# A graph layer and a sparse expert layer on one core: the first 16 slot tiles loaded by the scalar engine's queue instead of the sync engine's

## The chip, the cores and the metric

The kernel runs on one core of one Trainium2 chip. The metric is the device time of one execution in microseconds (us). Before the change it is 534.68 us, the median of 3 runs (534.58 to 535.22).

A core has five engines that run at the same time and wait for each other by semaphores: PE (TensorE, matmuls), DVE (VectorE), ACT (ScalarE), POOL (GpSimd) and SP (SyncE, which only issues transfers here). Each engine has a sequencer that works through its own program in order: instructions of the engine itself, and instructions that only the sequencer executes (reading a register, register arithmetic, issuing a transfer, waiting for a semaphore).

## What is computed

The input holds 8192 tokens of width 128, in 128 graphs of 64 nodes. Two layers follow each other, both with a residual sum:

```python
# graph layer, on x normalised (layernorm)
neighbor_sum = jnp.einsum('bnm,bmd->bnd', adjacency, x)
agg = epsilon * x + neighbor_sum
h = jnp.einsum('bnd,dh->bnh', agg, W1) + b1
h = jax.nn.silu(_rmsnorm(h, rms_weight))
out = jnp.einsum('bnh,hd->bnd', h, W2) + b2
...
# expert layer, on the sum normalised (layernorm): 8 experts, the best 2 of each token
gate_logits = xf @ Wg + bg
top_w, top_i = jax.lax.top_k(gate_logits, TOP_K)
top_w = jax.nn.softmax(top_w, axis=-1)
for e in range(E):
    h = jax.nn.gelu(xf @ W1[e] + b1[e], approximate=False)
    out = out + w_dense[:, e:e + 1] * (h @ W2[e] + b2[e])
```

The hidden width is 512 in both layers.

## The kernel before

The program of each engine is written out by hand, with its semaphores. The work has two stages.

**Token stage.** The tokens go through in 16 groups of 512 (`G = 16`, group 0 to 15), one step of each engine's loop a group, with the parts of several groups interleaved. For group g PE computes the aggregation, the first layer in four chunks (`first_layer`, L510, each 128 x 512), and the second layer (`second_layer`, L524) that sums over the four chunks. ACT turns each chunk into `hidden` (`silu`, L657); the first of the four also waits until the second layer of the group before is done. PE keeps the chunks in three banks, so the fourth chunk waits until the first silu has freed its bank. DVE adds the bias and takes mean and variance (`second_norm`, `var` at L781), computes the gate's scores and the two best experts (`chosen`, L805), and ACT the gate's weight (`tanh`, L662). PE counts with small matmuls how many earlier tokens chose each expert (`prefix`, L533 to L538), DVE makes a row number of it (`place_rows`, L814 to L828), and POOL writes each token's row (`payload`, 133 numbers: token, weights, mean, inverse deviation, the row itself) to that place in `dispatched_rows` in memory (`dispatch`, L389): 8 transfers a group, 4 for the token's best expert, 4 for its second. POOL also takes the power -0.5 of the variances (L375), in the same queue.

In each step s the parts belong to different groups. PE's step 15 has the two layers of group 15 and, behind them, the ranks (`prefix`) of group 14, which wait for `chosen` of group 14. ACT's step s has the four silus of group s and then `tanh` of group s - 1. On DVE the rows of group 14 are the last thing of its loop; `second_norm`, scores and rows of group 15 are put between the first tiles of the expert stage.

**Expert stage.** The rows lie sorted by expert and are taken in tiles of 128 (a slot tile): 71 tiles for the best experts and 71 for the second. A tile is loaded to one of 16 places of `slot_rows` (`RING = 16`), normed on DVE (`norm_slots`, L971), turned on PE (L592), copied on ACT (L691), sent through the expert's two layers (L599, gelu on ACT at L697, L614), finished on DVE (L977, L984) and written to the output by POOL (`write_tile`, L398 for the first 71, L401, which adds to the output, for the others). Tile 16 takes tile 0's place, so its load waits until POOL's write of tile 0 has landed (`added`).

The first 40 tiles (`EARLY`) hold rows of the first 12 groups only. Their table (which expert, which row: `early_expert`, `early_row`) is made by DVE at the end of its step 12 (`early_table`), and they may be loaded once the dispatches of those groups have landed (`early_dispatched`).

**The loads, in the kernel before.** All slot tiles are loaded by SP. `load_slots` reads the row's number from `early_row` to a register (`row_of`, L269), adds it to an address and issues the transfer (L319, 66.5 KB). The first 16 loads are spread by waits: 0 to 5 for points of PE's last steps, 6 to 15 each for the norm of tile i - 6:

```python
for i in range(RING):
    if i < 4:
        sp.wait_ge((h_done, h_done, prefix_done, l2_done)[i], ...)
    elif i < 6:
        sp.wait_ge(h_done, (C * (G - 1) + 1, C * G)[i - 4])
    else:
        sp.wait_ge(slots_normed, i - 5)
    load_slots(i)
```

Behind them on SP come the loads of tiles 16 to 39, and between these the transfers that fill each expert's last rows (`pad`, L312).

Of the kernel before, what the change touches and what calls it, by code (L numbers as in the profile page):

```python
# [16 lines left out]
JT = 4  # L17
GROUP = JT * P
SLOTS = 128
TOP_K = 2  # L20
RING = 16
# [4 lines left out]
EARLY_GROUPS = 12  # L26
# [20 lines left out]
def moe_gnn(nc, x, x_t, adj_t, epsilon, g_w1, g_b1, vectors, g_w2, g_b2, f_wg, f_bg, f_w1, f_w2, f_b2, out):  # L47
# [4 lines left out]
    C = H // P  # L52
    G = T // GROUP
# [17 lines left out]
    with ExitStack() as ctx:  # L71
        def sb(name, shape, dt=F32):
            return ctx.enter_context(nc.sbuf_tensor(name, shape, dt))

        def sem(name):
            return ctx.enter_context(nc.semaphore(name))

        rows = [nc.dram_tensor(f"dispatched_rows{k}", (DUMMY + SLOTS, WID), F32).ap() for k in range(TOP_K)]
# [87 lines left out]
        slot_rows = sb("slot_rows", [P, RING, WID])  # L166
# [9 lines left out]
        MS, PR, TO = 0, 64, 192  # L176

        LAST_GATE, LAST_RANKS = 2, 4
        TURN_BANK, Y_BANK, FH_BANKS = 5, X2_BANK, 3

        x_loaded = [sem(f"x_loaded{g}") for g in range(G)]
# [26 lines left out]
        h_done = sem("h_done")  # L208
        hidden_ready = sem("hidden_ready")
        l2_done = sem("l2_done")  # L210
# [8 lines left out]
        prefix_done = sem("prefix_done")  # L219
# [3 lines left out]
        early_dispatched = sem("early_dispatched")  # L223
# [5 lines left out]
        early_table_ready = sem("early_table_ready")  # L229
        tables_ready = sem("tables_ready")  # L230
        slots_loaded = [sem(f"slots_loaded{r}") for r in range(RING)]
        slots_normed = sem("slots_normed")
# [8 lines left out]
        added = [sem(f"added{r}") for r in range(RING)]  # L241

        def live(g):
            return 0 <= g < G

        def after(engine, semaphore, value):
            if value >= 1:
                engine.wait_ge(semaphore, value)

        def cols(g):  # L250
            return slice(g * JT, (g + 1) * JT)
# [10 lines left out]
        def row_of(engine, i):  # L262
            if i < EARLY:
                place = early_row[i:i + 1, 0:1]
            elif i < TILES:
                place = row_tab[i - EARLY:i - EARLY + 1, 0:1]
            else:
                place = row_tab[i - TILES:i - TILES + 1, 1:2]
            return engine.value_load(place, min_val=0, max_val=DUMMY)  # L269
# [4 lines left out]
        def _(sp):  # L274
# [38 lines left out]

            def load_slots(i):
                r = i % RING
                if i >= RING:
                    sp.wait_ge(added[r], 16 * (i // RING))
                first = row_of(sp, i)
                sp.dma_start(slot_rows[:, r, :],  # L319
                             rows[i // TILES][bass.ds(first, SLOTS), :]).then_inc(slots_loaded[r], 16)  # L320


            sp.wait_ge(early_table_ready, 1)
            sp.wait_ge(early_dispatched, 16 * JT * EARLY_GROUPS)
            for i in range(RING):
                if i < 4:
                    sp.wait_ge((h_done, h_done, prefix_done, l2_done)[i],
                               (C * (G - 2) + 1, C * (G - 1), G - 2, G - 1)[i])
                elif i < 6:
                    sp.wait_ge(h_done, (C * (G - 1) + 1, C * G)[i - 4])  # L330
                else:
                    sp.wait_ge(slots_normed, i - 5)
                load_slots(i)
            sp.wait_ge(ends_ready, 1)
            for i in range(RING, EARLY):
                load_slots(i)
# [296 lines left out]
        def _(act):  # L633
# [9 lines left out]
            def turn_w1():  # L643
                act.wait_ge(setup_pe, 2)
                act.copy(spare[:, 3 * H:4 * H], ps[:, 1, :]).then_inc(setup_act, 1)
                act.wait_ge(setup_pe, 3)
                act.activation(quad[:], ps[:, 2, 0:P], ACT.Copy, scale=1.0 / H).then_inc(setup_act, 1)
# [5 lines left out]
            def silu(s, c):  # L653
                act.wait_ge(h_done, C * s + c + 1)
                if c == 0:
                    after(act, l2_done, s)
                act.activation(hidden[:, c, :], ps[:, (C * s + c) % H_BANKS, :], ACT.Silu,  # L657
                               scale=vec_cols[:, GRW + c:GRW + c + 1]).then_inc(hidden_ready, 1)

            def tanh(g):  # L660
                act.wait_ge(gap_ready, g + 1)
                act.activation(half_tanh[:, cols(g)], gap[:, cols(g)], ACT.Tanh, scale=0.5).then_inc(tanh_ready, 1)  # L662

            def copy_agg(g):

                act.wait_ge(agg_done, g + 1)
                after(act, agg_r_ready, g - 2)
                act.activation(agg[:, g % 3, :], ps[:, AGG_BANK, :], ACT.Identity,  # L668
                               bias=ones[:, 0:1]).then_inc(agg_copied, 1)
# [3 lines left out]
            for s in range(-3, G):  # L673
                if s == -2:
                    turn_w1()
                if live(s):
                    if s == 0:
                        act.wait_ge(setup_dve, 5)
                    for c in range(C):
                        silu(s, c)  # L680
                if s == -2:
                    turn_w2()
                if live(s - 1):
                    tanh(s - 1)
                if live(s + 3):
                    copy_agg(s + 3)

            def copy_slots(i):
                act.wait_ge(slots_turned, i + 1)
# [368 lines left out]
```

## Time and profile before

| what | value |
|---|---|
| median of 3 runs | 534.68 us |
| the profiled execution, its time | 532.68 us |
| its span, first to last instruction | 530.8 us |
| mean granted clock of TensorE | 0.971 |
| busy: PE, POOL, DVE, ACT | 90%, 68%, 67%, 49% of the span |

The trace's times count from the start of the span. The token stage ends and the expert stage begins at about 230 us. "PEclk" is the granted share of TensorE's full clock of 2.4 GHz; 0.50 is 1.2 GHz. In a row of a timeline the brackets hold how long the engine had stood idle before the instruction and what ended that.

### The profile page before, as it was taken

What the parts mean: (1) busy time and instruction counts of PE and PEld (TensorE: products, weight loads), DVE (VectorE), ACT (ScalarE), POOL (GpSimd) and SP (SyncE); (2) the same over time, 40 slices, a digit from 0 to 9 for tenths busy, and PEclk for the clock granted to TensorE, in tenths of its full rate; (3) what the DMA queues carried; (4) which work ended last, traced back from release to release, by engine and by line L of the source; (5) the groups of instructions that cost most, each with busy time, mean ns of one, the idle gap of its engine ahead of it and who ended that gap; (6) DMA issues with size and microseconds to landing.
All of it is one profiled execution on the core that took longest, in us unless ns stands there. A gap on an engine that the chain in (4) does not pass through costs nothing. (4 is left out here: it accounts for less than half of the span.)

```text
span 530.8 us, 14004 instructions
## 1 busy us (share of the span) xinstructions
PE 479.6 (90%) x3693; PEld 425.7 (80%) x3693; DVE 355.2 (67%) x1486; ACT 261.6 (49%) x812; POOL 362.9 (68%) x334
## 2 busy tenths in 40 slices
PE   3697899999999998957979899999999999999993
PEld 2573677777777776757878899999999999999992
DVE  6748887666666665567745566666666766677762
ACT  2132222222233321335646667777777777777771
POOL 2423468888888887787777455555558888888886
PEclk9888999999999998979989999999999999999997
DMA  7990112222222211323134333222225555555541
GB/s 247 373 295 23 31 57 72 78 72 76 68 74 70 78 47 37 83 66 81 59 97 109 92 90 93 70 68 69 69 38 71 69 71 73 71 71 75 64 37 11
DMA packets 54576, 45.01 MB, mean 85 GB/s; under 512 B 9521, under 2 KB 46039, under 8 KB 54502
## 3 DMA queue, kind: packets, MB, share of 16 engines
q1 hardware_dynamic: 36480, 26.11, 18.5%
q0 software_dynamic: 16592, 17.13, 16.8%
q10 hardware_dynamic: 1430, 0.88, 0.5%
q8 instruction: 34, 0.56, 0.4%
q14 instruction: 40, 0.33, 0.2%
HBM read 25.75 MB, written 19.25 MB: 85 GB/s over the span
## 5 line engine op out<-in xcount | busy, mean ns | idle before, releaser
L697 ACT ACTIVATE gelu_t<-ps,block_w 128x128 f32<-128x128 f32 x568 | 162.3, 368 | 47.6 <-PE ps L599 47.4
L599 PE MATMUL ps<-slot_t,block_w 128*128 128x128 f32 x1136 | 153.9, 279 | 10.1 <-ACT slot_t L691 5.9
L389 POOL DMA_INDIRECT dispatched_rows<-payload,row_idx x128 | 127.4, 995 | 36.5 <-issue 33.8
L599 PEld LDWEIGHTS ps<-slot_t,block_w 128*128 128x128 f32 x1136 | 140.5, 195 | 13.9 <-ACT slot_t L691 7.8
L614 PE MATMUL ps<-experts,gelu_t 128*128 x1136 | 151.2, 276 | 0.2
L614 PEld LDWEIGHTS ps<-experts,gelu_t 128*128 128x128 f32 x1136 | 139.0, 193 | 0.6 <-issue 0.6
L401 POOL DMA_INDIRECT out_y<-y_out,slot_rows x71 | 112.7, 1588 | 24.4 <-issue 24.4
L398 POOL DMA_INDIRECT out_y<-y_out,slot_rows x71 | 70.6, 994 | 55.7 <-DVE y_out L984 49.9
L977 DVE TENSOR_TENSOR y_bias<-ps,block_w 128x128 f32<-128x128 f32 x142 | 41.4, 291 | 70.9 <-PE ps L614 69.5
L965 DVE COPY block_w<-experts 128x644 f32 x142 | 71.3, 502 | 1.3 <-issue 1.2
L524 PE MATMUL ps<-w2e,hidden 128*128 128x136 f32 x512 | 68.6, 283 | 0.0
L971 DVE TENSOR_SCALAR slot_n<-slot_rows 128x128 f32<-128x128 f32 x142 | 56.9, 403 | 16.8 <-DMA slot_rows<-dispatched_rows 16.6
L524 PEld LDWEIGHTS ps<-w2e,hidden 128*128 128x128 f32 x512 | 64.4, 194 | 0.0
L510 PE MATMUL ps<-agg_r,w1b 128*128 128x512 f32 x128 | 62.7, 616 | 0.0
L657 ACT ACTIVATE hidden<-ps,vec_cols 128x512 f32<-128x512 f32 x64 | 44.0, 687 | 36.5 <-PE ps L510 36.5
L691 ACT COPY slot_t<-ps 128x128 f32<-128x128 f32 x142 | 37.6, 265 | 40.5 <-PE ps L592 39.2
L668 ACT ACTIVATE agg<-ps,ones 128x512 f32<-128x512 f32 x16 | 11.0, 687 | 72.6 <-PE ps L480 68.7
L370 POOL TENSOR_TENSOR rstd<-var,neg_half 128x4 f32<-128x4 f32 x16 | 16.9, 1058 | 40.6 <-DVE var L725 40.6
L592 PE MATMUL ps<-ident,slot_n 128*128 128x128 f32 x142 | 39.2, 277 | 4.2 <-DVE slot_n L971 4.2
L510 PEld LDWEIGHTS ps<-agg_r,w1b 128*128 128x128 f32 x128 | 23.1, 200 | 17.4 <-issue 17.4
L987 DVE TENSOR_SCALAR y_out<-y_bias,slot_rows 128x128 f32<-128x128 f32 x71 | 31.9, 449 | 2.5
L662 ACT ACTIVATE half_tanh<-gap 128x4 f32<-128x4 f32 x16 | 3.3, 206 | 51.3 <-DVE gap L799 51.3
(135 smaller groups left out, 451.4 us busy)
## 6 DMA issues: line engine op xcount, KB each, us to landing
slot_rows<-dispatched_rows SPq DMA_DIRECT2D x142, 66.5 KB, 2.0
xs<-in_x SPq DMA_DIRECT2D x16, 256.0 KB, 8.3
xs_t<-in_x_t SPq DMA_DIRECT2D x16, 256.0 KB, 2.9
experts<-in_f_w SPq DMA_DIRECT2D x16, 256.0 KB, 5.2
out_y<-y_out,slot_rows POOLq DMA_INDIRECT x142, 2.9
adj_in<-in_adj_t SPq DMA_DIRECT2D x16, 128.0 KB, 5.1
dispatched_rows<-payload,row_idx POOLq DMA_INDIRECT x128, 2.4
dispatched_rows<-pad_rows SPq DMA_DIRECT2D x18, 66.5 KB
```

Of the source, the lines that this page charges most:

```text
L389: pool.indirect_dma_start(rows[k], bass.IndirectOffsetOnAxis(row_idx[:, g, j * TOP_K + k:j * TOP_K + k + 1], 0), payload[:, g * JT + j, 0: ...
L398: pool.indirect_dma_start(out, token, y_out[:, r, :], None, bounds_check=T - 1, oob_is_err=False).then_inc(added[r], 16)
L401: pool.indirect_dma_start(out, token, y_out[:, r, :], None, bounds_check=T - 1, oob_is_err=False, compute_op=ALU.add).then_inc(added[r], 16)
L510: pe.matmul(bank(n % H_BANKS, 0, GROUP), w1b[:, c * P:(c + 1) * P], agg_r[:, s % 2, :], start=True, stop=True).then_inc(h_done, 1)
L524: mm = pe.matmul(x2_part(j), hidden[:, c, j * P:(j + 1) * P], w2e[:, c, :], start=False, stop=(c == C - 1))
L599: mm = pe.matmul(bank((2 * i + c // 2) % FH_BANKS, c % 2 * SLOTS, SLOTS), block_w[:, i % BLOCKS, c * P:(c + 1) * P], slot_t[:, i % 2, :], ...
L614: mm = pe.matmul(bank(Y_BANK + i % 2, 0, P), gelu_t[:, i % 2, c, :], experts[:, bass.ds(at + (OW2 + c * P), P)], start=(c == 0), stop=(c = ...
L657: act.activation(hidden[:, c, :], ps[:, (C * s + c) % H_BANKS, :], ACT.Silu, scale=vec_cols[:, GRW + c:GRW + c + 1]).then_inc(hidden_ready, 1)
L697: act.activation(gelu_t[:, i % 2, c, :], ps[:, (2 * i + c // 2) % FH_BANKS, c % 2 * SLOTS:(c % 2 + 1) * SLOTS], ACT.Gelu, bias=block_w[:, ...
L965: dve.tensor_copy(block_w[:, i % BLOCKS, :], experts[:, bass.ds(at, OW2)]).then_inc(block_ready, 1)
L971: dve.tensor_scalar(slot_n[:, i % (AHEAD + 1), :], row[:, X2:WID], row[:, MEAN:MEAN + 1], row[:, RSTD:RSTD + 1], ALU.subtract, ALU.mult).t ...
L977: dve.tensor_tensor(y_bias[:, i % 2, :], ps[:, Y_BANK + i % 2, 0:P], block_w[:, i % BLOCKS, OB2:OB2 + P], ALU.add).then_inc(y_chain, 1)
```

## The change

The first 16 slot tiles are loaded by ACT. Loads 0 to 5 stand at the end of ACT's step 14, behind `tanh` of group 13; loads 6 to 9 stand one behind each of the four silus of group 15; loads 10 to 15 stand behind `tanh` of group 14, ahead of the first slot copy. SP's first slot load is that of tile 16. All waits that spread the loads are gone; the two waits for the table and the early dispatches stand ahead of load 0 on ACT.

```diff
--- before.py
+++ after.py
@@ -176,6 +176,8 @@
         MS, PR, TO = 0, 64, 192
 
         LAST_GATE, LAST_RANKS = 2, 4
+
+        FIRST_LOADS = 6
         TURN_BANK, Y_BANK, FH_BANKS = 5, X2_BANK, 3
 
         x_loaded = [sem(f"x_loaded{g}") for g in range(G)]
@@ -313,24 +315,11 @@
 
             def load_slots(i):
                 r = i % RING
-                if i >= RING:
-                    sp.wait_ge(added[r], 16 * (i // RING))
+                sp.wait_ge(added[r], 16 * (i // RING))
                 first = row_of(sp, i)
                 sp.dma_start(slot_rows[:, r, :],
                              rows[i // TILES][bass.ds(first, SLOTS), :]).then_inc(slots_loaded[r], 16)
 
-
-            sp.wait_ge(early_table_ready, 1)
-            sp.wait_ge(early_dispatched, 16 * JT * EARLY_GROUPS)
-            for i in range(RING):
-                if i < 4:
-                    sp.wait_ge((h_done, h_done, prefix_done, l2_done)[i],
-                               (C * (G - 2) + 1, C * (G - 1), G - 2, G - 1)[i])
-                elif i < 6:
-                    sp.wait_ge(h_done, (C * (G - 1) + 1, C * G)[i - 4])
-                else:
-                    sp.wait_ge(slots_normed, i - 5)
-                load_slots(i)
             sp.wait_ge(ends_ready, 1)
             for i in range(RING, EARLY):
                 load_slots(i)
@@ -661,6 +650,10 @@
                 act.wait_ge(gap_ready, g + 1)
                 act.activation(half_tanh[:, cols(g)], gap[:, cols(g)], ACT.Tanh, scale=0.5).then_inc(tanh_ready, 1)
 
+            def load_slots(i):
+                first = row_of(act, i)
+                act.dma_start(slot_rows[:, i, :], rows[0][bass.ds(first, SLOTS), :]).then_inc(slots_loaded[i], 16)
+
             def copy_agg(g):
 
                 act.wait_ge(agg_done, g + 1)
@@ -678,12 +671,22 @@
                         act.wait_ge(setup_dve, 5)
                     for c in range(C):
                         silu(s, c)
+                        if s == G - 1:
+                            load_slots(FIRST_LOADS + c)
                 if s == -2:
                     turn_w2()
                 if live(s - 1):
                     tanh(s - 1)
                 if live(s + 3):
                     copy_agg(s + 3)
+                if s == G - 2:
+                    act.wait_ge(early_table_ready, 1)
+                    act.wait_ge(early_dispatched, 16 * JT * EARLY_GROUPS)
+                    for i in range(FIRST_LOADS):
+                        load_slots(i)
+
+            for i in range(FIRST_LOADS + C, RING):
+                load_slots(i)
 
             def copy_slots(i):
                 act.wait_ge(slots_turned, i + 1)
```

ACT's program at the end of the token stage. Before: `tanh` of group 13, the four silus of group 15, `tanh` of group 14, the first slot copies.

```order
L662 ACTIVATE half_tanh<-gap 128x4 [waits gap_ready]
L657 ACTIVATE hidden<-ps,vec_cols 128x512 [waits l2_done,h_done]
L657 ACTIVATE hidden<-ps,vec_cols 128x512 [waits h_done] x3
L662 ACTIVATE half_tanh<-gap 128x4 [waits gap_ready]
L691 COPY slot_t<-ps 128x128 [waits slots_turned] x2
L697 ACT_TABLE_LOAD
```

Now, from the same `tanh` of group 13 (its line is L651 here) to the end of load 0; the last four rows follow five more times, without the waits, before the first silu of group 15:

```order
L651 ACTIVATE half_tanh<-gap 128x4 [waits gap_ready]
L271 TENSOR_LOAD early_row [waits early_dispatched,early_table_ready]
L271 ISA x2
L655 ISA
L655 DMA slot_rows<-dispatched_rows 128x133
```

And now from the first silu of group 15 (L646 here) to the second; the same five rows, silu and load, follow each other four times:

```order
L646 ACTIVATE hidden<-ps,vec_cols 128x512 [waits l2_done,h_done]
L271 TENSOR_LOAD early_row
L271 ISA x2
L655 ISA
L655 DMA slot_rows<-dispatched_rows 128x133
L646 ACTIVATE hidden<-ps,vec_cols 128x512 [waits h_done]
```

A load is a register read, three register instructions and the transfer. ACT has no such instructions in the token stage before; now it has 16 loads, 10 of them ahead of the last `tanh` of its loop.

SP's program, from the transfers of the token stage's end on. Before, the first load, and the second with its own wait:

```order
L309 DMA dispatched_rows<-pad_rows 128x133
L269 TENSOR_LOAD early_row [waits h_done,early_dispatched,early_table_ready]
L269 ISA x2
L319 ISA
L319 DMA slot_rows<-dispatched_rows 128x133
L269 TENSOR_LOAD early_row [waits h_done]
```

Now the first load is that of tile 16, which waits for the write of tile 0:

```order
L311 DMA dispatched_rows<-pad_rows 128x133
L271 TENSOR_LOAD early_row [waits added0,ends_ready]
L271 ISA x2
L320 ISA
L320 DMA slot_rows<-dispatched_rows 128x133
L313 TENSOR_LOAD region_end
```

Sixteen loads have left SP's queue, and with them the waits of SP for PE and DVE in this stretch. The programs of PE, DVE and POOL are the same in both kernels.

## Rows read from the trace of the kernel before

**Rows 1.** The page: the chain that ended last, and norms of slots.
```profile
POOL out_y L401 13%; POOLq L71 1%; DMA out_y<-y_out,slot_rows 0%; POOLq L437 0%; POOLq L401 0%; POOLq L395 0%
...
L971 DVE TENSOR_SCALAR slot_n<-slot_rows 128x128 f32<-128x128 f32 x142 | 56.9, 403 | 16.8 <-DMA slot_rows<-dispatched_rows 16.6
```
**Rows 2.** Timeline of ACT: start us, us, engine, line, operation [idle before <-releaser].
```profile
217.05 0.21 ACT L662 ACTIVATE half_tanh<-gap 128x4 f32<-128x4 f32 x1 [1.74 <-DVE gap L799]
220.40 0.69 ACT L657 ACTIVATE hidden<-ps,vec_cols 128x512 f32<-128x512 f32 x1 [3.15 <-PE ps L510]
...
222.98 0.69 ACT L657 ACTIVATE hidden<-ps,vec_cols 128x512 f32<-128x512 f32 x1 [0.17 <-PE ps L510]
228.19 0.20 ACT L662 ACTIVATE half_tanh<-gap 128x4 f32<-128x4 f32 x1 [4.52 <-DVE gap L799]
233.71 0.48 ACT L691 COPY slot_t<-ps 128x128 f32<-128x128 f32 x2 [5.32 <-PE ps L592]
```
**Rows 3.** Timeline of PE.
```profile
202.12 1.10 PE L487 MATMUL ps<-agg,quad 128*128 128x512 f32 x2 [2.47 <-DVE agg_r L762]
...
203.74 3.47 PE L524 MATMUL ps<-w2e,hidden 128*128 128x136 f32 x16
...
219.26 3.68 PE L510 MATMUL ps<-agg_r,w1b 128*128 128x512 f32 x8
...
223.24 2.02 PE L524 MATMUL ps<-w2e,hidden 128*128 128x136 f32 x16
...
226.48 1.09 PE L524 MATMUL ps<-w2e,hidden 128*128 128x136 f32 x8
228.68 0.20 PE L533 MATMUL ps<-chosen,before 128*128 128x64 bf16 x1 [1.11 <-DVE chosen L805]
...
233.22 0.66 PE L592 MATMUL ps<-ident,slot_n 128*128 128x128 f32 x2 [4.18 <-DVE slot_n L971]
...
270.26 1.13 PE L599 MATMUL ps<-slot_t,block_w 128*128 128x128 f32 x8 [3.18 <-issue]
```
**Rows 4.** Timeline of DVE.
```profile
229.08 0.22 DVE L814 TENSOR_TENSOR row_cand<-ps,next_row 128x64 f32<-128x64 f32 x1 [0.46 <-PE ps L538]
...
232.73 1.12 DVE L971 TENSOR_SCALAR slot_n<-slot_rows 128x128 f32<-128x128 f32 x4 [0.17 <-issue]
...
235.90 0.17 DVE L781 TENSOR_SCALAR var<-payload 128x4 f32<-128x4 f32 x1
...
248.34 0.17 DVE L828 CAST row_idx<-row_f 128x8 int32<-128x8 f32 x1
```
**Rows 5.** Timeline of POOL.
```profile
236.87 1.04 POOL L375 TENSOR_TENSOR payload<-var,neg_half 128x4 f32<-128x4 f32 x1
...
248.78 0.96 POOL L389 DMA_INDIRECT dispatched_rows<-payload,row_idx  x1 [0.74 <-DVE row_idx L828]
```
**Rows 6.** Sequencers, by line: ns min/median/max, first and last start us.
```profile
L269 SPq TENSOR_LOAD <-early_row x2: 272/370/467, 213.2 to 214.6; - x2
...
L269 SPq TENSOR_LOAD <-early_row x5: 270/272/275, 233.1 to 237.6; - x5
L269 SPq FUSED_REGOPS  x5: 152/152/152, 233.4 to 237.9; - x5
...
L319 SPq DMA_DIRECT2D slot_rows<-dispatched_rows x4: 338/338/338, 233.8 to 237.2; - x4
...
1.17 0.46 ACTq L635 DMA_DIRECT2D block_w<-in_g_w  x1
```
**Rows 7.** DVE at slot 16: its timeline, and its register read (265.5 to 270.05).
```profile
269.41 0.35 DVE L971 TENSOR_SCALAR slot_n<-slot_rows 128x128 f32<-128x128 f32 x1 [3.62 <-DMA slot_rows<-dispatched_rows]
...
L260 DVEq TENSOR_LOAD <-early_expert x1: 314/314/314, 269.5 to 269.5; - x1
```
**Rows 8.** PE, PEld, DVE, ACT, POOL busy (instructions), PEclk, DMA share, GB/s.
```profile
204.00:206.00 2.00, 2.00 (x10) 2.00 (x10) 1.27 (x13) 0.21 (x1) 1.65 (x2) 0.50 0.21 68
```
**Rows 9.** SP's waits: line, waited for, us in total, times, longest.
```profile
SPq L317 <- DMA out_y<-y_out,slot_rows: 14.8, 2, 14.0
```

## The prediction

> **What bounds the kernel now.** I read the page first, then the lists of waits, then each engine's timeline around the point where the token stage hands over to the expert stage (200 to 270 us). The page's chain that ended last is POOL's adding output writes, 13% of the span, which belong to the last 71 tiles alone [rows 1]; so for this change the question is what sets the start of the expert stage. ACT is idle there most of the time: it starts tanh of group 13 at 217.05, then nothing until the first silu of group 15 at 220.40; the fourth silu ends at 222.98 + 0.69 = 223.67; tanh of group 14 comes at 228.19, the first slot copy at 233.71 [rows 2]. PE runs the first layer of group 15 from 219.26, its second layer from 223.24 to 226.48 + 1.09 = 227.57, waits 1.11 for `chosen`, starts the rank matmuls at 228.68, and then stands 4.18 until the first slot tile is normed [rows 3]. DVE takes the ranks at 229.08, norms four slots from 232.73 without a wait for a load, and has group 15's variance at 235.90 + 0.17 and its rows at 248.34 + 0.17 [rows 4]. POOL takes that variance at 236.87, as soon as it is free, and waits 0.74 for those rows [rows 5]. So POOL is behind DVE, DVE behind PE's last second layer, and that layer behind ACT's four silus: nothing in this chain has more than about 1.1 us to spare.
>
> **What is removed.** SP loses 16 loads. Nobody waited for them: all slot waits of the page (16.8 us) [rows 1] lie after the first 16 tiles, the first and longest ending at 269.41 [rows 7]. SP itself stood 14.0 us for the first output write before its next load [rows 9]. I cost the removal at nothing; if SP's loads had been late, DVE's norms at 232.73 would show it.
>
> **What is added, one load.** A load is a register read from `early_row`, register work and a DMA issue. On SP five such steps stand back to back: the reads start from 233.1 to 237.6, so 4.46 / 4 = 1.115 us a step, and the first one after a long wait took 213.2 to 214.6, 1.4 us [rows 6]. The trace has no such step on ACT. Lower bound: the main parts alone, 0.27 + 0.15 + 0.34 = 0.76 us [rows 6]. Upper bound: ACT's own DMA issue at the kernel's start took 0.46 where SP's takes 0.34 [rows 6], so 1.115 + 0.12 = 1.235. I take SP's 1.115 and 1.4, the same instructions in the same order.
> The Trainium skill, "DMA: Bandwidth & Descriptors", section Latency and other measured facts, puts the floor of a `tensor_load` at about 600 ns; this trace's row has 272 ns, and the measurement decides. By the page's figure a step would be an estimated 1.44 us and the result about 540.5.
>
> **Where ACT's sequencer stands.** Does a load step run while an ACT instruction ahead of it still waits for a semaphore? On DVE the trace shows the order: the norm of slot 16 waits 3.62 us for its load and starts at 269.41, and the register read behind it in the program, whose own data had long been there, starts at 269.5, not at 265.5 [rows 7]. So I let ACT's steps begin when the instruction ahead of them has started, and let them overlap its run.
>
> **The sum.** The waits of the six early loads are met: SP passed the same waits at 213.2 [rows 6]. ACT starts them at 217.1 behind tanh 13: 1.4 + 5 x 1.115 = 6.98, done at 224.08. The first silu of group 15 moves from 220.40 to 224.1, **3.7 us** late. Each of the next three has one load between it and the one before: 1.14 us apart, not 0.86. Starts 224.1, 225.24, 226.38, 227.52; the last ends at 228.21 instead of 223.67.
> PE's second layer needs that last silu at its fourth chunk. Its 16 passes start 0.116 apart from 223.24 [rows 3], so the seventh, the first that reads chunk 3, ran at 223.94; it now runs at 228.25, 4.31 later. From there to the layer's end PE has 227.57 - 223.94 = 3.63 us of work: end at 231.88. Of the shift 1.11 was a wait for `chosen`, so the rank matmuls start at 231.9 instead of 228.68: **+3.2**.
> DVE's ranks move from 229.08 to 232.3, the norms and tile 0 with them. ACT's last six loads start behind tanh 14 (now 227.52 + 1.14 = 228.66) and end at 228.7 + 6.7 = 235.4; the first slot copy is wanted at 233.71 + 3.2 = 236.9, so they stay hidden with 1.5 to spare. Without that cover each step would cost its 1.1 us.
> POOL: the variance comes at 236.07 + 3.2 = 239.3, POOL is free at 236.84, so it stands 2.4 us; the remaining 0.8 it loses at the rows of group 15, where it waits already (0.74, of which about 0.3 is issue) [rows 5]. Its dispatches, its first output write, SP's load of slot 16 and every tile after that move by the same 3.2. I find no slack behind it: DVE's and PE's waits at slot 16 are for POOL, which is equally late.
> **Clock.** After a wait of 2.47 us PE's granted clock was 0.50, that is 1.2 GHz (204 to 206) [rows 8], and 16 passes of the second layer took 3.47 instead of 2.02 [rows 3], 1.45 us more. In the changed kernel PE has nothing from about 222.0, when the third chunk of the first layer is through (the fourth needs the bank that the first silu frees), to 224.85: 2.8 us, a little more than 2.47. Bounds: nothing, and 3.63 x (3.47 / 2.02 - 1) = 2.6 us for the whole rest of the layer at 1.2 GHz. I take 0.5, a third of the row's 1.45, since PE will spend most of such a stretch waiting for silus anyway.
> Sum: +3.7. The profiled execution took 532.68 (span 530.8 and 1.9 around it), 2.0 (0.4%) under the median of 534.68; 536.4 against the profile is **538.4** against the median.
>
> **Rivals.**
> *A, not slower: the sequencer goes ahead.* If ACT hands tanh 13 to a queue and reads on, the six loads run from 213.2, when their data is there, to 220.2, before the first silu at 220.40; the next four end at 224.7 with the last silu started about 223.6, 0.6 late, inside PE's 1.11; the last six end at 231.4, before 233.71. Time 534.7, no change. It decides if ACT's first load starts before 217.05. Against it: [rows 7]; for it: those are DVE's rows, not ACT's. The Trainium skill, "Perfetto Trace Analysis", section Per-instruction lifecycle (DVE / Act engine instruction), says this: an instruction goes into a wait queue and the sequencer is then ready to fetch the next. By that rule the result is 534.7; the trace's norm of slot 16 does not agree.
> *B, slower by more: ACT starts no load before the silu ahead has ended.* The silus come 1.115 + 0.69 = 1.8 apart, the last ends at 230.2, the layer's seventh pass is 6.3 late, the ranks 5.2; with the clock term 2, 541.9. For it: no ACT row. Against it: DVE's read began 0.1 us after the norm started, which runs 0.35 [rows 7].
> *C, faster: SP, free of the 16 loads, serves slot 16 sooner,* and PE's wait of 3.18 before 270.26 [rows 3] shrinks. At most 3.2 back, so 531.5 if the silus also stay hidden. Against it: SP already waited 14.0 us there [rows 9].
>
> **Numbers.** 0.2% is 1.07 us, about what a measurement of this kernel tells from no change. Forecast 0.74, A 0.12, B 0.09, C 0.05. The lower step bound, 0.76, gives: loads done at 217.1 + 1.05 + 5 x 0.76 = 221.95, silus at their old 0.86, the last over at 225.3, ranks +0.3, so 535.0; the upper, 1.235, gives ranks +4.2, and with a slow clock for the rest of the layer 541.5, of which I take 541.0. The range 535.0 to 541.0 leaves out A, most of B, and C. Slower is the forecast but for its lowest corner (0.01), and B: 0.82. Same is A and that corner: 0.13. Faster is C: 0.05.
>
> **What would show it.** ACT's loads starting right after tanh 13, about 1.1 us apart; silus of group 15 some 1.14 apart, the first near 224; PE idle some 2.8 us before the fourth chunk of the first layer; ranks on DVE near 232.3; POOL standing over 2 us for group 15's variance; everything from POOL's first output write on later by the same amount. I am wrong if the first load starts before tanh 13, if the steps on ACT are far from 1.1 us, if PE's layer ends before 229, or if POOL's first output write has not moved with DVE.

## The result and the profile after

Over 17 executions of each kernel on the same chip the median is 537.19 us after (535.38 to 541.19) and 534.28 before: the ratio is 1.006, with a 95% interval of 1.0041 to 1.0078. That is 3.2 us slower (2.2 to 4.2). The profiled execution took 536.76, its span is 534.0, against 532.68 and 530.8 before.

The whole profiled execution runs a little behind the one before ahead of the change already: tanh of group 13 starts at 217.59, not 217.05, 0.54 later. So all distances below are counted from that tanh. The yardstick is the start of the ranks on DVE: before, 229.08 - 217.05 = 12.03 us behind it [rows 2, 4].

ACT's timeline after, in the columns start, duration, engine, line, operation, idle time before and its releaser. ACTq is ACT's sequencer; its row spans the issuing of the loads, from the start of the first issue to the end of the last, not the time until the data lands:

```profile
217.59 0.20 ACT L651 ACTIVATE half_tanh<-gap 128x4 f32<-128x4 f32 x1 [1.74 <-DVE gap L802]
218.55 5.70 ACTq L655 DMA_DIRECT2D slot_rows<-dispatched_rows  x6
224.35 0.69 ACT L646 ACTIVATE hidden<-ps,vec_cols 128x512 f32<-128x512 f32 x1 [6.56 <-issue]
225.04 0.34 ACTq L655 DMA_DIRECT2D slot_rows<-dispatched_rows  x1
225.43 0.69 ACT L646 ACTIVATE hidden<-ps,vec_cols 128x512 f32<-128x512 f32 x1 [0.39 <-issue]
...
227.93 0.69 ACT L646 ACTIVATE hidden<-ps,vec_cols 128x512 f32<-128x512 f32 x1 [0.71 <-issue]
...
229.02 0.20 ACT L651 ACTIVATE half_tanh<-gap 128x4 f32<-128x4 f32 x1 [0.41 <-DVE gap L802]
229.71 5.63 ACTq L655 DMA_DIRECT2D slot_rows<-dispatched_rows  x6
237.49 0.55 ACT L694 COPY slot_t<-ps 128x128 f32<-128x128 f32 x2 [8.27 <-PE ps L581]
```

Six loads now fill the gap between tanh 13 and the first silu of group 15. Before, ACT stood 3.15 us there and PE ended it [rows 2]; now it stands 6.56 and "issue" ends it: nothing that the profile shows was missing, ACT's own sequencer was busy. The first silu is 6.76 us behind tanh 13 instead of 3.35, the last ends 11.03 behind it instead of 6.62, 4.41 later. The last six loads end at 229.71 + 5.63 = 235.34, ahead of the slot copy at 237.49, and that one waits for PE.

The register reads by line, from 217 to 225 us: how many, ns min/median/max, first and last start.

```profile
L271 ACTq TENSOR_LOAD <-early_row x7: 279/282/468, 217.6 to 224.4; - x7
```

The first read starts with tanh 13, the seventh at 224.4, just behind the start of the first silu at 224.35 and not behind its end at 225.04.

PE's timeline after, same columns:

```profile
219.80 2.82 PE L499 MATMUL ps<-agg_r,w1b 128*128 128x512 f32 x6
225.09 1.12 PE L499 MATMUL ps<-agg_r,w1b 128*128 128x512 f32 x2 [2.47 <-ACT hidden L646]
...
226.52 1.25 PE L513 MATMUL ps<-w2e,hidden 128*128 128x136 f32 x6
228.67 1.43 PE L513 MATMUL ps<-w2e,hidden 128*128 128x136 f32 x10 [0.90 <-ACT hidden L646]
...
232.25 0.19 PE L522 MATMUL ps<-chosen,before 128*128 128x64 bf16 x1
...
237.01 0.73 PE L581 MATMUL ps<-ident,slot_n 128*128 128x128 f32 x2 [4.41 <-DVE slot_n L974]
```

Before, the first layer ran as one row of 8 and the second layer's 16 passes as one row [rows 3]. Now each is cut by a wait for ACT: the fourth chunk of the first layer stands 2.47 us for the first silu, the seventh pass of the second layer 0.90 us for the last. The rank matmul at 232.25 has no bracket any more: the 1.11 us of wait for `chosen` [rows 3] is used up.

DVE's, and then POOL's timeline after:

```profile
232.63 0.23 DVE L817 TENSOR_TENSOR row_cand<-ps,next_row 128x64 f32<-128x64 f32 x1 [3.47 <-PE ps L527]
...
236.51 1.11 DVE L974 TENSOR_SCALAR slot_n<-slot_rows 128x128 f32<-128x128 f32 x4 [0.16 <-issue]
...
239.68 0.17 DVE L784 TENSOR_SCALAR var<-payload 128x4 f32<-128x4 f32 x1
```
```profile
239.94 1.07 POOL L364 TENSOR_TENSOR payload<-var,neg_half 128x4 f32<-128x4 f32 x1 [2.77 <-DVE var L784]
...
252.85 0.96 POOL L378 DMA_INDIRECT dispatched_rows<-payload,row_idx  x1 [1.68 <-DVE row_idx L831]
...
268.50 1.00 POOL L387 DMA_INDIRECT out_y<-y_out,slot_rows  x1 [0.31 <-issue]
```

The ranks stand 15.04 us behind tanh 13 instead of 12.03: +3.0. POOL now waits 2.77 us for group 15's variance, where it waited for nothing, and 1.68 for its rows, where it waited 0.74 [rows 5]. Its first output write moves from 264.43 to 268.50, 4.1 later. From tile 36 on each tile is 3.2 us later than before, and the span ends 3.2 later, the 0.54 from ahead of the change included. The page has the same chain at the end (POOL's adding output writes, 12% of the span) and fewer waits of DVE for slots, 13.1 us in place of 16.8 [rows 1], which gave nothing back:

```profile
L974 DVE TENSOR_SCALAR slot_n<-slot_rows 128x128 f32<-128x128 f32 x142 | 56.6, 401 | 13.1 <-DMA slot_rows<-dispatched_rows 12.9
```

The granted clock of PE stayed at full speed through the disputed stretch (columns as in [rows 8]):

```profile
224.00:226.00 2.00, 0.91 (x2) 0.49 (x3) 0.00 (x0) 1.26 (x2) 1.69 (x2) 1.00 0.62 134
226.00:228.00 2.00, 1.65 (x11) 1.18 (x9) 0.77 (x7) 0.87 (x3) 1.78 (x3) 1.00 0.53 101
```

### The profile page after: what moved, and what is told of

The parts are those of the page before. It is cut to its first block and busy times, and to the rows that moved or that the text cites. A ratio compares the mean times of both kernels' runs of the same rounds, so it can differ in the third digit from the quotient of the medians.

```text
span 534.0 us, 14006 instructions
## 1 busy us (share of the span) xinstructions
PE 480.2 (90%) x3693; PEld 425.7 (80%) x3693; DVE 354.2 (66%) x1486; ACT 261.7 (49%) x812; POOL 362.9 (68%) x334
## 5 line engine op out<-in xcount | busy, mean ns | idle before, releaser
L588 PEld LDWEIGHTS ps<-slot_t,block_w 128*128 128x128 f32 x1136 | 140.7, 195 | 13.1 <-issue 6.8
L974 DVE TENSOR_SCALAR slot_n<-slot_rows 128x128 f32<-128x128 f32 x142 | 56.6, 401 | 13.1 <-DMA slot_rows<-dispatched_rows 12.9
L646 ACT ACTIVATE hidden<-ps,vec_cols 128x512 f32<-128x512 f32 x64 | 44.0, 687 | 41.3 <-PE ps L499 33.6
L990 DVE TENSOR_SCALAR y_out<-y_bias,slot_rows 128x128 f32<-128x128 f32 x71 | 30.8, 434 | 2.5
L987 DVE SCALAR_TENSOR_TENSOR y_out<-y_bias,slot_rows 128x128 f32<-128x128 f32 x71 | 25.1, 354 | 2.5
```

Source lines behind the costliest of these rows:

```text
L588: mm = pe.matmul(bank((2 * i + c // 2) % FH_BANKS, c % 2 * SLOTS, SLOTS), block_w[:, i % BLOCKS, c * P:(c + 1) * P], slot_t[:, i % 2, :], ...
L974: dve.tensor_scalar(slot_n[:, i % (AHEAD + 1), :], row[:, X2:WID], row[:, MEAN:MEAN + 1], row[:, RSTD:RSTD + 1], ALU.subtract, ALU.mult).t ...
```

## The experiments

Line numbers shift by a few between kernels; the operations' names tell which is which. This table gathers the yardsticks from each kernel's timelines. "Clock" is the granted clock behind PE's wait ahead of the fourth chunk.

| kernel | first silu behind tanh 13 | PE's wait, fourth chunk | clock | ranks behind tanh 13 | span |
|---|---|---|---|---|---|
| before | 3.35 | none | 1.00 | 12.03 | 530.8 |
| after | 6.76 | 2.47 | 1.00 | 15.04 | 534.0 |
| after, second profile (e8) | 6.72 | 3.37 | 0.50 | 15.16 | 534.8 |
| after, third profile (e9) | 6.75 | 3.38 | 0.50 | 15.20 | 534.3 |
| before again (e0) | 3.36 | none | 1.00 | 12.03 | 531.8 |
| SP at once (e1) | 3.36 | none | 1.00 | 12.03 | 531.0 |
| reads only (e2) | 3.58 | none | 1.00 | 12.04 | 531.5 |
| loads in idle places (e3) | 2.41 | none | 1.00 | 12.03 | 530.6 |
| three first (e4) | 3.63 | 0.28 | 1.00 | 12.03 | 534.6 |
| six only (e5) | 6.70 | 2.41 | 0.50 | 15.09 | 536.0 |
| six only again (e10) | 6.74 | 3.40 | 1.00 | 13.46 | 532.4 |
| between silus only (e6) | 3.49 | none | 1.00 | 12.03 | 532.3 |
| eight first (e7) | 8.88 | 4.58 | 0.50 | 18.51 | 539.0 |

PE does not stand at a fixed distance from tanh 13. In e3, e4, e8, e9 and e10 that tanh had waited 2.65 to 2.69 us for DVE, in the others 1.73 or 1.74: PE was 0.9 us further ahead there. That is why the first silu can come 2.41 behind tanh 13 in e3, and why PE's wait is 3.4 in e8, e9 and e10 where it is 2.4 to 2.5 in the first profile and in e5. The ranks are not moved by it, as a PE that is ahead waits that much longer for `chosen` (2.05 us in e3, not 1.11). What goes with the 0.9 us stands in the last section.

### Are early transfers in a burst the cause? SP issues the 16 loads back to back

The diff is against the kernel before: no wait spreads the loads, all else stays on SP.

```diff
             for i in range(RING):
-                if i < 4:
-                    sp.wait_ge((h_done, h_done, prefix_done, l2_done)[i],
...
-                else:
-                    sp.wait_ge(slots_normed, i - 5)
                 load_slots(i)
```

> SP keeps the 16 loads, but issues them back to back as soon as the early dispatches have landed (213.2), without the waits that spread them. Theory T (the cost is the time of ACT's sequencer ahead of and between the silus of group 15): nothing on the path moves; silus 0.86 apart from about 220.4, ranks on DVE near 229.1, time that of before, ratio 1.000 (0.998 to 1.002). Rival X (the cost is that 16 transfers come early and in a burst among POOL's dispatches, or that the spreading waits are gone): as slow as the change, ratio about 1.006.

Measured: 534.17 against 533.22, ratio 1.002 (0.9993 to 1.0047). SP's queue, then DVE's ranks:

```profile
214.77 17.24 SPq L319 DMA_DIRECT2D slot_rows<-dispatched_rows  x16
```
```profile
229.44 0.22 DVE L807 TENSOR_TENSOR row_cand<-ps,next_row 128x64 f32<-128x64 f32 x1 [0.46 <-PE ps L531]
```

The 16 transfers leave in one row of 17.24 us, most of it inside the token stage, and the ranks stand where they did, 12.03 behind tanh 13 at 217.41. Neither the early transfers nor the missing spread explains the loss.

### Register reads alone on ACT

Against the kernel before: SP keeps its loads, and ACT reads the same 16 numbers at the places where the change has its loads, with no transfer behind them. The numbers are not used.

```diff
+            def read_row(i):
+                row_of(act, i)
...
                         silu(s, c)
+                        if s == G - 1:
+                            read_row(6 + c)
...
+                if s == G - 2:
...
+                    for i in range(6):
+                        read_row(i)
+
+            for i in range(10, RING):
+                read_row(i)
```

> The kernel before, with SP's 16 loads as they were; ACT reads the 16 registers at the places where the changed kernel loads (6 ahead of the silus of group 15, one behind each, 6 behind tanh of group 14), and issues no transfer. In the changed trace a step without the address and the transfer is about 0.54 us (the first 0.75). T: 0.75 + 5 x 0.54 = 3.45 from 217.1, first silu at 220.5 (+0.1), silus still 0.86 apart, ranks unmoved, ratio 1.000 (0.998 to 1.002): half a step fits into ACT's gap of 3.15, a whole one does not. Rival R (a register read among ACT's instructions holds it longer than its own row shows): first silu past 222, ratio over 1.003.

Measured: 533.46, ratio 0.9994 (0.9972 to 1.0016). The first silu, on ACT:

```profile
221.19 1.33 ACT L657 ACTIVATE hidden<-ps,vec_cols 128x512 f32<-128x512 f32 x2 [3.37 <-PE ps L510]
```

It comes 0.23 us later than before, and PE's spare time covers that. Six reads fit the old gap of 3.35 us between tanh 13 and the silu but for those 0.23; six whole steps, each with its address and its transfer, take until 6.76.

### Fourteen loads on ACT, in its idle places

Against the changed kernel: two loads before tanh 13, two behind it, none between the silus, five behind the fourth silu, five behind tanh 14; SP issues the last two.

```diff
-                        if s == G - 1:
-                            load_slots(FIRST_LOADS + c)
                 if s == -2:
                     turn_w2()
+                if s == G - 2:
...
+                    for i in range(0, 2):
+                        load_slots(i)
+                if s == G - 1:
+                    for i in range(4, 9):
+                        load_slots(i)
                 if live(s - 1):
                     tanh(s - 1)
...
+                if s == G - 2:
+                    for i in range(2, 4):
+                        load_slots(i)
+
+            for i in range(9, 14):
+                load_slots(i)
```

> ACT issues 14 of the 16 loads, but where it stands idle: two behind the last silu of group 14, two behind tanh 13, none between the silus of group 15, five behind the last of them, five behind tanh 14; SP issues loads 14 and 15 when the early dispatches have landed. T, with 1.05 us a step and 1.28 for the first: loads 0 and 1 end at 216.96, ahead of tanh 13 (217.05); 2 and 3 at 219.2, ahead of the first silu (220.40); 4 to 8 at 228.3, tanh 14 0.1 late; 9 to 13 at 233.6, ahead of the first slot copy (233.71). Nothing moves, ratio 1.000 (0.998 to 1.003). Rival X (transfers from ACT's queue, or their early burst, cost): ratio about 1.006, as nearly all of them are there. If the sequencer went ahead of a waiting tanh, loads 2 and 3 would be issued before tanh 13 starts.

Measured: 534.08, ratio 0.9994 (0.9968 to 1.0021). ACT's timeline:

```profile
214.88 1.43 ACTq L663 DMA_DIRECT2D slot_rows<-dispatched_rows  x2
217.30 0.20 ACT L659 ACTIVATE half_tanh<-gap 128x4 f32<-128x4 f32 x1 [2.68 <-DVE gap L814]
218.08 1.39 ACTq L663 DMA_DIRECT2D slot_rows<-dispatched_rows  x2
219.71 0.69 ACT L654 ACTIVATE hidden<-ps,vec_cols 128x512 f32<-128x512 f32 x1 [2.21 <-PE ps L507]
```

Nearly as many loads on the same engine cost nothing, so it is the place that costs. The rows also settle the order of the sequencer: loads 0 and 1 go out at 214.88, so their data was there; loads 2 and 3 need nothing more, yet they follow only when tanh 13 has started at 217.30, after 2.68 us of waiting for DVE.

### The six loads ahead of the silus alone

Against the kernel before: loads 0 to 5 move to ACT, behind tanh 13; SP keeps 6 to 15 with their waits.

```diff
-            for i in range(RING):
...
+            for i in range(6, RING):
+                sp.wait_ge(slots_normed, i - 5)
                 load_slots(i)
...
+                if s == G - 2:
+                    act.wait_ge(early_table_ready, 1)
+                    act.wait_ge(early_dispatched, 16 * JT * EARLY_GROUPS)
+                    for i in range(6):
+                        load_slots(i)
```

> Only loads 0 to 5 go to ACT, behind tanh 13 as in the change; 6 to 15 stay on SP with their waits for the norms. Theory T, with the step as measured in the changed trace (the first silu 6.76 us behind tanh 13): first silu of group 15 at 223.8 (+3.4), the others 0.86 apart again, the last over at 227.1, the seventh pass of the second layer 3.2 late, less PE's old wait of 1.1: ranks +2.1, everything behind them too, ratio about 1.004 (1.002 to 1.006). If the loads between the silus made the delay: ratio 1.000.

Measured: 535.8 against 533.89, ratio 1.0028 (1.0007 to 1.0049), +1.5 us (0.4 to 2.6). The profiled execution took 537.76, the longest of the twelve. Its PE:

```profile
225.77 1.12 PE L502 MATMUL ps<-agg_r,w1b 128*128 128x512 f32 x2 [2.41 <-ACT hidden L649]
...
227.32 3.56 PE L516 MATMUL ps<-w2e,hidden 128*128 128x136 f32 x16
...
233.03 0.19 PE L525 MATMUL ps<-chosen,before 128*128 128x64 bf16 x1
```

Behind a wait of 2.41 us sixteen passes took 3.56 us, not 2.02 [rows 3]: this time the clock had fallen. From the fourth chunk to the rank matmul PE needed 233.03 - 225.77 = 7.26 us. The same kernel was profiled a second time:

> The kernel with loads 0 to 5 alone on ACT once more, word for word. In its first profile a wait of PE of 2.41 us ahead of the fourth chunk was followed by a clock of 0.50 (sixteen passes of the second layer 3.56 us) and the ranks came 15.09 us behind tanh 13 on DVE. Theory 1: the clock may stay at 1.00 here; then sixteen passes take 2.0 us and the ranks come about 14.1 us behind tanh 13 (12.03 before plus the 2.1 expected without a fall). Theory 2: 0.50 again, sixteen passes near 3.5 us, ranks about 15.1 us behind tanh 13.

That execution took 534.32. Its PE:

```profile
225.37 1.12 PE L502 MATMUL ps<-agg_r,w1b 128*128 128x512 f32 x2 [3.40 <-ACT hidden L649]
...
226.79 2.02 PE L516 MATMUL ps<-w2e,hidden 128*128 128x136 f32 x16
...
230.96 0.19 PE L525 MATMUL ps<-chosen,before 128*128 128x64 bf16 x1
```

A longer wait, 3.40 us, since PE was 0.9 us further ahead, and no fall: 2.02 for the sixteen passes and 230.96 - 225.37 = 5.59 to the rank matmul. So the fall cost 7.26 - 5.59 = 1.67 us here. It belongs to an execution, not to the kernel: the first theory of the expectation holds. My size for the case without a fall, 14.1, was 0.6 too high (13.46 measured), and the same +2.1 stood in the expectation for the first profile, where +3.1 came with a fall. What counts is the fourth chunk, and it had about 0.9 us to spare in the first profile of before: it ran near 222.0, the first silu that frees its bank ended at 220.40 + 0.69 = 221.09 [rows 2, 3]. So the first silu's delay of 3.4 became 2.5 on PE, and 1.4 behind the 1.11 of the wait for `chosen`.

### The four loads between the silus alone

Against the kernel before: loads 6 to 9 move to ACT, one behind each silu; SP keeps the other twelve with their waits.

```diff
...
                         silu(s, c)
+                        if s == G - 1:
+                            load_slots(6 + c)
...
```

> Only loads 6 to 9 go to ACT, one behind each silu of group 15; 0 to 5 and 10 to 15 stay on SP with their waits. T: first silu on time, then 1.08 apart, the last 0.66 late; the seventh pass had 0.27 to spare, so the layer ends 0.4 late, inside PE's wait of 1.1: ranks unmoved, ratio 1.000 (0.998 to 1.002). Six loads alone give +2.1, four between them alone nothing, both +3.0, since the wait of 1.1 can be used up once only. If the loads between the silus made the delay: ratio 1.003 or more.

Measured: 534.04, ratio 0.9983 (0.9958 to 1.0008). PE, then DVE:

```profile
226.07 1.43 PE L525 MATMUL ps<-w2e,hidden 128*128 128x136 f32 x10 [0.60 <-ACT hidden L658]
...
229.96 0.20 PE L534 MATMUL ps<-chosen,before 128*128 128x64 bf16 x1
```
```profile
230.36 0.22 DVE L824 TENSOR_TENSOR row_cand<-ps,next_row 128x64 f32<-128x64 f32 x1 [0.46 <-PE ps L539]
```

PE does wait for the last silu, 0.60 us, and the layer ends later, but the rank matmul then finds `chosen` ready and starts 11.63 us behind tanh 13, exactly as before (228.68 - 217.05). The four loads alone fit in the 1.11 us. With the six ahead of them there is nothing left to fit in: six alone +1.4 (without a fall), four alone 0, both +3.0.

### Three or eight loads ahead of the silus

One number of the changed kernel: `FIRST_LOADS = 3`, with nine loads then left behind tanh 14, and `FIRST_LOADS = 8`, with four left there.

```diff
-        FIRST_LOADS = 6
+        FIRST_LOADS = 3
```

> The changed kernel with FIRST_LOADS = 3: three loads ahead of the first silu of group 15, four between, nine behind tanh 14. T: the three fit (217.1 + 1.28 + 2 x 1.05 = 220.5, first silu +0.1), silus 1.09 apart, the last ends near 224.5, 0.8 late, inside PE's wait of 1.11, so the ranks stay near 229.1. But the nine loads end at 228.2 + 9.4 = 237.6, 3.9 behind the first slot copy's old start: the cover is gone, and the first tile is 3.9 late though POOL gets the variance of group 15 on time. POOL is late only at the rows of group 15, by about 3.5: ratio 1.005 to 1.007. If only the silus mattered: ratio 1.000.

Measured: 537.06 against 533.22, ratio 1.0079 (1.0054 to 1.0104), +4.2 us. ACT's timeline:

```profile
218.42 2.56 ACTq L655 DMA_DIRECT2D slot_rows<-dispatched_rows  x3
221.09 0.69 ACT L646 ACTIVATE hidden<-ps,vec_cols 128x512 f32<-128x512 f32 x1 [3.42 <-PE ps L499]
...
229.38 9.15 ACTq L655 DMA_DIRECT2D slot_rows<-dispatched_rows  x9
238.57 0.43 ACT L694 COPY slot_t<-ps 128x128 f32<-128x128 f32 x2 [9.77 <-issue]
```

The ranks do not move, but the three loads do not quite hide ahead of the first silu. They end at 218.42 + 2.56 = 220.98, and the silu starts 0.1 later, as it does behind six loads (224.25, 224.35), so they end its wait although the bracket names PE; in the kernel before it came 1.14 us behind the start of PE's first layer [rows 2, 3], here 221.09 - 218.72 = 2.37. What that costs PE, 0.28 us at the fourth chunk and 0.58 at the last silu, is taken up by its wait for `chosen`. But nine loads do not hide behind tanh 14: they last until 229.38 + 9.15 = 238.53, and the first slot copy, which came 4.63 us behind the ranks [rows 2, 4], comes 9.08 behind them (238.57 - 229.49). The loss has moved to the other cover and grown.

```diff
-        FIRST_LOADS = 6
+        FIRST_LOADS = 8
```

> The changed kernel with FIRST_LOADS = 8: eight loads ahead of the first silu, four between, four behind tanh 14. T: two steps more, 2.1 us: first silu 8.85 behind tanh 13 (225.9), last over near 229.9, ranks +4.85, ratio 1.009. PE stands some 4.5 us before its fourth chunk of the first layer instead of 2.47. Clock: 2.47 us without work left the granted clock at 1.00 in the changed kernel; a wait of 4.18 ahead of the expert stage is followed by 0.50 in both kernels. If it falls here too, the rest of the second layer is slower: another 1 to 2.6 us, ratio 1.011 to 1.014. If the loads cost only up to some number: 1.006 again.

Measured: 539.46 against 533.89, ratio 1.0087 (1.0054 to 1.012), +4.6 us (2.9 to 6.4). ACT, then PE:

```profile
218.77 7.80 ACTq L655 DMA_DIRECT2D slot_rows<-dispatched_rows  x8
226.68 0.69 ACT L646 ACTIVATE hidden<-ps,vec_cols 128x512 f32<-128x512 f32 x1 [8.67 <-issue]
...
228.12 0.69 ACT L646 ACTIVATE hidden<-ps,vec_cols 128x512 f32<-128x512 f32 x1 [0.75 <-issue]
```
```profile
227.41 2.08 PE L499 MATMUL ps<-agg_r,w1b 128*128 128x512 f32 x2 [4.58 <-ACT hidden L646]
...
230.19 3.57 PE L513 MATMUL ps<-w2e,hidden 128*128 128x136 f32 x16
```

Two more loads put the first silu 8.88 - 6.76 = 2.1 us further back: 1.06 a load. In this execution, at 540.89 the longest of its six, the clock fell as well (2.08 for two passes that took 1.12), and the ranks came 6.5 us late.

### The kernel before, and the changed kernel, profiled again

> The kernel before once more, for a second profile. In the changed kernel the shift against before falls from 4.1 to 3.2 us between tiles 15 and 36. If that stretch takes up part of a delay, this profile has the same shift against the first one ahead of it and behind it; if it is a difference between executions, the shift moves by some tenths or more there too.

Measured: 533.67, span 531.8. Tanh 13 stands at 218.05, 1.00 us later than in the first profile, the ranks 12.03 behind it, and the span ends 1.0 later: single profiles of one kernel differ by this much ahead of the change. That is why the yardsticks count from tanh 13. Behind the ranks they differ as well. POOL's rows for group 15 and its first output write in this profile:

```profile
251.05 0.96 POOL L389 DMA_INDIRECT dispatched_rows<-payload,row_idx  x1 [1.83 <-DVE row_idx L828]
...
266.85 1.00 POOL L398 DMA_INDIRECT out_y<-y_out,slot_rows  x1 [0.30 <-issue]
```

With nothing changed POOL stands 1.83 us for these rows, not 0.74 [rows 5], and its first write is 2.4 us later than in the first profile, 1.4 more than tanh 13. At tile 36 the writes are 1.7 later, at the end of the span 1.0. So this stretch can lose over a microsecond in one execution and win it back. Part of it goes with the clock: the eight matmuls of the first tile's second layer took 1.88 us here (from 238.81) and 1.06 in the first profile (from 237.63).

> The changed kernel once more, word for word, for one look at the clock. In its first profile PE stood 2.47 us before the fourth chunk of group 15's first layer and the granted clock stayed 1.00 behind it. Theory 1, the clock behind such a wait differs from execution to execution: this execution may show 0.50 in some part of the stretch from 222 to 233 us, and if it does, the ranks come on DVE later than 14.5 to 15.1 us behind tanh 13 (15.04 in the first profile) by 0.5 to 2.6 us. Rival theory 2, what ACT issues in the stretch decides it (the six and four loads of the change against the six alone of the other kernel): 1.00 again, ranks 15.0 us behind tanh 13. By both the first silu of group 15 comes 6.7 to 6.8 us behind tanh 13.

> The changed kernel a third time, for the same reason. Theory 1: 0.50 or 1.00 behind the wait, not bound to be as in the other two executions. Theory 2: 1.00 again, ranks 15.0 us behind tanh 13.

Measured: 536.58 and 536.13. PE in the second profile, and its clock there:

```profile
225.53 1.67 PE L499 MATMUL ps<-agg_r,w1b 128*128 128x512 f32 x2 [3.37 <-ACT hidden L646]
...
227.90 2.78 PE L513 MATMUL ps<-w2e,hidden 128*128 128x136 f32 x16
...
232.84 0.19 PE L522 MATMUL ps<-chosen,before 128*128 128x64 bf16 x1
```
```profile
226.00:228.00 2.00, 2.00 (x7) 1.34 (x6) 0.36 (x2) 1.24 (x2) 1.78 (x3) 0.50 0.47 114
```

Both executions fell to 0.50 where the first had kept 1.00, so theory 2 is out. The fall hardly counts in this kernel: from the fourth chunk to the rank matmul PE needs 7.31 and 7.32 us with it, 7.16 without (232.25 - 225.09). At full clock PE stood 0.90 us for the last silu; at half clock it fills that wait with slower work.

## Why the prediction came out as it did

**The place and the order of the loads: right.** ACT's first load started with tanh 13 and not before it. Rival A, the sequencer going ahead of a waiting instruction, is refuted by the reads from 217.6 on, and by loads 2 and 3 of the kernel with loads in idle places. The rule of the Trainium skill cited there, "Perfetto Trace Analysis", section Per-instruction lifecycle (DVE / Act engine instruction), does not agree with these rows, and the measurement decides. Rival B, a load only behind the end of the silu, is refuted by the seventh read at 224.4. Rival C, a gain at slot 16, did not come: DVE's waits for slots shrank by 3.7 us, and all tiles were still later.

**The price of a step: slightly too high.** I took 1.115 us from SP. On ACT six issues span 5.70 us, so (5.70 - 0.34) / 5 = 1.07; the eight give (7.80 - 0.34) / 7 = 1.07. The first silu came 3.4 us late instead of 3.7. The read itself took 0.28 us (median) in the row of reads above. The floor of about 600 ns that the Trainium skill, "DMA: Bandwidth & Descriptors", section Latency and other measured facts, gives for a `tensor_load` would have made the step longer still; the measurement decides. (By the sum's own steps that estimate of 1.44 a step comes to about 541.0, not 540.5.) The silus stood 1.08, 1.10 and 1.40 apart, where I had 1.14. The one long step holds in this profile a gap of 0.3 us between two register instructions that no row explains. It belongs to the ninth load: from the eighth issue to the ninth ACT took 1.33 to 1.50 us in all six profiles in which it issues nine or more, wherever the ninth stands (with eight first, between the first two silus: 228.12 - 226.68 = 1.44), and the loads around it mostly 1.04 to 1.14. Its cause stays open.

**From the last silu to the ranks: right.** It ended 4.41 us late, the seventh pass followed it at once, 228.67, and 3.58 us of work led to the rank matmuls (I had 3.63). The wait of 1.11 for `chosen` was paid once. The ranks came 3.0 late, where I had 3.2.

**The clock: the term that was mis-sized.** "I take 0.5, a third of the row's 1.45, since PE will spend most of such a stretch waiting for silus anyway." The reason was right and the size too large: measured 0 in the first profile, where nothing fell, and 0.15 in the two where it did. Where PE does not wait for silus, with six loads alone, the same fall costs 1.67. The row that it was taken from [rows 8] was also only one of two outcomes: the same wait ahead of the aggregation was followed by 0.50 in eight of the thirteen profiles and by 1.00 in five. The forecast was 538.4, or +3.7; measured is +3.2. Without the term the steps of the prediction give +3.2 too, in part by luck: its steps were 0.3 us too dear ahead of the first silu, the four silus stood 3.58 us apart in all and not 3.42, as it did not have the long step of the ninth load, and in the profile the ranks came 3.0 late.

**Behind the ranks: the path right, "no slack" not borne out.** POOL stood 2.77 us for the variance (I had 2.4) and 0.94 more at the rows (0.8); the first was 0 in both profiles of before, but at the rows the unchanged kernel's second profile shows as much, so these 0.94 are not shown to be the change's. The spans carry the loss on: the three profiles of the changed kernel end 3.2, 4.0 and 3.5 us later than the first of before. Less the shift of tanh 13 (0.54, 1.02, 0.42) that is 2.7, 3.0 and 3.1, of 3.0, 3.1 and 3.2 at the ranks. Counted in the same way, other profiles agree less well: with six loads alone the span ends 3.9 late for ranks 3.1 late, in its second profile 0.8 for 1.4, with eight first 7.5 for 6.5. And the second profile of before lost 1.4 us behind its ranks and had them back at the end. So "I find no slack behind it" is not shown; what the profiles show is that most of the loss stays, within about 1 us in a single one. Where the difference arises and goes among the tiles is open.

**The last six loads: hidden, as predicted.** They ended 2.1 us before the slot copy started. With nine loads there the cover breaks, and each step beyond it costs its (9.15 - 0.34) / 8 = 1.1 us, as the prediction put it.

## What to carry to other kernels

A transfer with an address read at run time is not free for the engine that issues it: here some 1.07 us of that engine's own program, in order, behind whatever instruction stands ahead of it, and SP had that time to spare while ACT had it only in certain gaps. So price the gap, not the engine: list the idle times of the issuing engine with what ended each, put in as many steps as fit, and remember that slack further down (here 1.11 us at `chosen`) is one account that all delays draw on, so parts that cost nothing alone can cost in full together. A clock fall behind the new wait cost 1.67 us here where PE had no other wait to fill, and about 0.15 where it had one.

## What was unexpected in the hardware

PE's granted clock after nearly equal waits was not the same from one execution to the next, with one and the same program. Waits of 2.41, 3.37, 3.38 and 4.58 us ahead of the fourth chunk were followed by 0.50 (1.2 GHz), waits of 2.47 and 3.40 by 1.00 (2.4 GHz). The same holds ahead of the change. Every profile has a wait of 2.46 to 2.49 us ahead of the aggregation that ends at 202 to 204 us [rows 3], and in eight of the thirteen the clock behind it was 0.50 (204 to 206), in e3, e4, e8, e9 and e10 it stayed at 1.00. Two executions of the changed kernel, the first and the second profile:

```profile
202.67 1.10 PE L476 MATMUL ps<-agg,quad 128*128 128x512 f32 x2 [2.48 <-DVE agg_r L765]
...
204.10 3.65 PE L513 MATMUL ps<-w2e,hidden 128*128 128x136 f32 x16
```
```profile
203.88 1.10 PE L476 MATMUL ps<-agg,quad 128*128 128x512 f32 x2 [2.49 <-DVE agg_r L765]
...
205.28 2.02 PE L513 MATMUL ps<-w2e,hidden 128*128 128x136 f32 x16
```

The five without a fall there are the five in which PE is 0.9 us further ahead at tanh 13. What decides between the two outcomes is not settled by these runs.
